# A transformer layer in one block: routing of the experts in three stages, the first expert's tiles beside the last group's routing

## The diff under test

Both attentions and the mixture of experts become one block; the expert stage's buffers are put over attention's. The first expert's weights are loaded during the last head of self-attention; its gate and up weights are split in there on VectorE and ScalarE, and the first group's transposes stand before attention's last product. The table of slots is read in three stages: after two groups (columns of the first tile), after three (tiles two and three), and after four (the rest). To make a column final early, the first expert's count is raised to at least 128 after two groups and 384 after three. The first three tiles' products are placed between the last group's routing steps. One half of the one-hots goes to GpSimd. The softmax weights are stored in three parts. The spare rows of the output stand before the tokens.

The diff, cut to its core:

```diff
-NSLOT = 46
+NSLOT = 48
+HEAD = 3
 # self_attention, ScalarE and VectorE, steps of the last head
+            if round_gate_up:
+                act.wait_ge(qk_full, 5 * (i + 1))
+                round_gate_up(0, 0, range(2 * g - 2, 2 * g - 1))
             outputs_high(i, ot_hi)
+            if round_gate_up:
+                round_gate_up(0, 0, range(2 * g - 1, 2 * g))
...
+            if gate_up_low:
+                gate_up_low(0, 0, range(2 * g - 2, 2 * g - 1))
+                copy_qk(i + 1, [2])
+                gate_up_low(0, 0, range(2 * g - 1, 2 * g))
+                copy_qk(i + 1, [3])
+                copy_qk(i + 1, [4])
+                normalise3(g - 1)
 # self_attention, TensorE
-                project_out(i, kvh, [1])
+                project_out(i, kvh, [1, 2])
                 values(i + 1)
-                project_out(i, kvh, [2, 3])
+                project_out(i, kvh, [3])
...
+            turn_tokens, rest = following["tensor"](pe)
+            turn_tokens(0)
             project_out(LAST, KVH - 1, range(GT), last=True)
+            rest()
 # mixture_of_experts, GpSimd
+        pool.wait_ge(con_in, 16)
+        for g in (0, 1):
+            pool.wait_ge(located, g + 1)
+            one_hots(pool, g, 1, hot_pool)
...
+        pool.wait_ge(slot_done, 1)
+        gather(0, 2 * SOME)
+        pool.wait_ge(located, 3)
+        one_hots(pool, 2, 1, hot_pool)
...
+        pool.wait_ge(slot_done, 2)
+        following(1, 3 * SOME)
+        pool.wait_ge(located, 4)
+        one_hots(pool, 3, 1, hot_pool)
+        following(2, 3 * SOME)
...
+        pool.wait_ge(weight_out[2], 16)
+        pool.wait_ge(slot_done, 3)
+        pool.wait_ge(table_done, 1)
...
+        following(3)
+        scatter(0)
 # mixture_of_experts, TensorE, after the routing of groups 0 to 3
+            invert(2)
+            turn_inputs(0)
+            pe.wait_ge(gu_lo, CH_GU)
+            project_gate(0, 0)
+            project_up(0)
+            turn_inputs(1)
             rank_tokens(3)
+            project_gate(1, 0)
+            turn_activations(1)
+            project_up(0)
+            turn_inputs(2)
             invert(3)
+            pe.wait_ge(dn_lo, CH_DN)
+            project_down(1, 0)
+            following(2, 0, 0)
 # mixture_of_experts, VectorE
+        def at_least_so_many(g, n):
+            chain(dve.tensor_scalar(earlier[:, (g + 1) * SOME, 0:1], earlier[:, (g + 1) * SOME, 0:1], float(n), None, ALU.max))
+        def rows_of_slots(g, part):
+            dve.wait_ge(inverted, g + 1)
+            if g == 1:
+                chain(dve.tensor_copy(taken[:, :], slots))
+            else:
+                chain(dve.tensor_tensor(taken[:, :], taken[:, :], slots, ALU.add))
+            chain(dve.tensor_scalar(unused[:, part], taken[:, part], 0.0, spare, ALU.is_ge, ALU.mult))
+            dve.scalar_tensor_tensor(slot_row[:, part], taken[:, part], float(TOK + P), unused[:, part], ALU.add, ALU.add).then_inc(slot_done, 1)
...
+            pick(0)
+            locate(0)
+            down_low(0, 0)
+            pick(1)
+            below_top(EARLY)
+            combine(EARLY, 1)
+            locate(1)
+            at_least_so_many(1, P)
+            rows_of_slots(1, slice(0, 1))
+            pick(2)
+            below_top(MID)
+            combine(MID, 2)
+            locate(2)
+            at_least_so_many(2, HEAD * P)
+            dve.wait_ge(rms_done, 2)
+            pick(3)
+            below_top(LATE)
+            rows_of_slots(2, slice(1, HEAD))
             inputs_low(0)
             capture(0)
+            cubic(0)
+            times_gate(0)
+            gelu(0)
+            inputs_low(1)
+            activate(0, 0)
+            capture(1)
+            locate(3)
+            activations_low(1)
+            cubic(1)
+            times_gate(1)
+            gelu(1)
+            inputs_low(2)
+            activate(1, 0)
+            capture(2)
+            rows_of_slots(3, slice(HEAD, E * COLS))
+            tables()
+            combine(LATE, 3)
+            following(2, 0, 0)
+            gate_up_low(1, 1, range(CH_GU))
```

More of the change, by code:

```diff
@@ new lines, in mixture_of_experts, with sem, row_of @@
+    EARLY, MID, LATE = slice(0, 2 * SOME), slice(2 * SOME, 3 * SOME), slice(3 * SOME, NT)
+    put = mem["place"]
+    def sem(name):
+        return mem["stack"].enter_context(nc.semaphore("moe_" + name))
+    def row_of(where, skip, *made):
+        out = []
+        for name, shape, dt in made:
+            out.append(put("moe_" + name, shape, dt, at=where, skip=skip))
+            skip += (int(np.prod(shape[1:])) + 7) // 8 * 8
+        return out
+    gu_raw = put("moe_gu_raw", [P, NP2, D], at="raw")
@@ new lines, in mixture_of_experts @@
+    dn_raw = put("moe_dn_raw", [P, KC, D], at="raw", skip=NP2 * D)
+    con, zero, rw, power, stats, mean_sq, inv_rms, earlier = row_of(
+        "raw", 3 * KC * D, ("con", [P, RC["end"]], F32), ("zero", [P, D + E], F32), ("rw", [P, KC, E], F32), ("power", [P, NT], F32),
+        ("stats", [P, SOME, 6], F32), ("mean_sq", [P, NT], F32), ("inv_rms", [P, NT], F32), ("earlier", [P, NT + 1, E], F32))
+    iota_e, threshold, tri = (con[:, RC[n]:RC[n] + w] for n, w in (("iota_e", E), ("threshold", NT), ("tri", E * E)))
@@ new lines, in mixture_of_experts @@
+    xnt = put("moe_xnt0", [P, KC, D], at="out_hi"), put("moe_xnt1", [P, KC, D], at="out_lo")
+    hots = put("moe_hots", [P, 4 * TOPK, D], F32R, at="wo_hi")
+    logit_t = (poly, inner)
+    turn = mem["turn"]
+    gate, up, down, logits_even = (mem["core"][:, k, :] for k in range(4))
+    logits = (logits_even, down)
+    logits_t = (gate, up)
+    ranks = mem["proj"][:, 0, 0:2 * SOME * E].rearrange("p (a t e) -> p a t e", a=2, t=SOME)
+    slots = mem["proj"][:, 1, 0:E * COLS]
+    con_in, rw_in, zeroed, zero_out = sem("con_in"), mem["rw_in"], sem("zeroed"), sem("zero_out")
@@ new lines, in mixture_of_experts @@
+    slot_done, table_done = sem("slot_done"), sem("table_done")
+    shifted, exp_done, weight_done = sem("shifted"), sem("exp_done"), sem("weight_done")
+    weight_out = [sem(f"weight_out{n}") for n in range(3)]
+    gu_in, dn_in = ([sem(f"{n}_in{c}") for c in range(k)] for n, k in (("gu", CH_GU), ("dn", CH_DN)))
+    gu_hi, gu_lo, dn_hi, dn_lo = sem("gu_hi"), sem("gu_lo"), sem("dn_hi"), sem("dn_lo")
+    picked, gathered, placed, added = sem("picked"), sem("gathered"), sem("placed"), sem("added")
@@ new lines, in mixture_of_experts, with normed_tile, group, row_hot @@
+    pe_hold, act_hold, dve_hold, pool_hold, sp_hold = mem["holds"]
+    def normed_tile(t):
+        return x_sb[:, t, :] if t < FIRST else xn_last[:, t - FIRST, :]
+    def group(g):
+        return slice(g * SOME, (g + 1) * SOME)
+    def row_hot(g, j):
+        return hots[:, 2 * (g % 2) + j, :].rearrange("p (t m) -> p t m", m=P)
+    def slot_hot(g, j):
+        return hots[:, 2 * TOPK + 2 * (g % 2) + j, :].rearrange("p (t s) -> p t s", s=E * COLS)
+    def one_hots(eng, g, j, made):
+        at_least(eng, inverted, g - 1)
+        for t in range(SOME):
+            at = g * SOME + t
+            eng.tensor_scalar(row_hot(g, j)[:, t, :], iota_p, row[:, j, at:at + 1], None, ALU.is_equal).then_inc(made, 1)
+            eng.tensor_scalar(slot_hot(g, j)[:, t, :], iota_c, col[:, j, at:at + 1], token[:, at:at + 1],
+                              ALU.is_equal, ALU.mult).then_inc(made, 1)
@@ L1172, in expert, with over_tiles, end_of @@
+    def over_tiles(eng, first, following):
+        def end_of(e):
+            return eng.value_load(table[0:1, bass.ds(END_AT + e, 1)], min_val=2, max_val=NSLOT - 2)
+        def expert(e, u):
+            zeroth = isinstance(e, int) and e == 0
+            if zeroth:
                 stop = end_of(e)
-                with eng.Fori(begin + 1, stop) as s:
+                with eng.Fori(HEAD, stop) as s:
                     following(s, e, u)
                 return stop
-            expert(0, 0)
@@ new lines, in expert, with sync, load, load_gate_up @@
+            begin = end_of(e - 1)
+            first(begin, e, u)
+            stop = end_of(e)
+            with eng.Fori(begin + 1, stop) as s:
+                following(s, e, u)
+            return stop
+        eng.wait_ge(table_done, 1)
+        expert(0, 0)
+        with eng.Fori(0, E // 2 - 1) as k:
+            for u in (1, 0):
+                expert(2 * k + (1 if u else 2), u)
+        return expert(E - 1, 1)
+    def sync(sp):
+        def load(raw, sem, first_piece, chunk):
+            part = slice(chunk * CH, (chunk + 1) * CH)
+            sp.dma_start(raw[:, part, :], experts[bass.ds(first_piece + chunk * CH, CH)].rearrange("n p d -> p n d")
+                         ).then_inc(sem[chunk], 16)
+        def load_gate_up(e):
+            for chunk in range(CH_GU):
+                if not isinstance(e, int) or e > 0:
+                    sp.wait_ge(gu_lo, CH_GU * (e - 1) + chunk + 1)
+                    sp.sem_inc(sp_hold, 1)
+                load(gu_raw, gu_in, e * (3 * KC), chunk)
```

(213 more changed lines are left out.)

795 lines of the change are left out of this document (290 added, 505 removed).

## What the kernel has to compute

```python
x = x + cross_attention(layernorm(x), ctx_512)        # x: 64 x 32 tokens, width 512, float32
x = x + self_attention(layernorm(x))                  # 16 heads, 4 key/value heads
x = x + moe(layernorm(x))

def moe(x):                                           # 2048 tokens, E = 8 experts, top 2
    router_input = x * rsqrt(mean(x**2) + 1e-6) * rsqrt(512) * router_scale
    logits = router_input @ router_logits             # 512 x 8
    probs, choices = softmax(logits), top_k(logits, 2)
    weights = probs / sum(probs of the chosen two)
    for expert e, over the tokens that chose it:      # tokens sorted by expert
        out += weight * expert_scale[e] * (gelu(x @ gate[e]) * (x @ up[e])) @ down[e]   # each 512 x 512
```

## Baseline

| | before |
|---|---|
| median of 3 runs, us | 1116.43 (1115.78 to 1118.8) |
| profiled execution, us | 1117.43 |
| its span, us | 1115.7 |
| PE busy | 1038.4 us (93%) |
| DVE busy | 638.7 us (57%) |
| ACT busy | 315.0 us (28%) |
| POOL busy | 138.3 us (12%) |

### Its profile

The page is one execution under the profiler, slowest core; times in us unless marked ns, Lnnn a source line. Parts: engine busy times, 40 slices in busy tenths (PEclk is TensorE's granted clock), DMA queues, the critical chain, the costliest instruction groups (busy, mean ns, idle before and its releaser), DMA issues. The chain is left out here.

```text
span 1115.7 us, 24689 instructions
## 1 busy us (share of the span) xinstructions
PE 1038.4 (93%) x9672; PEld 845.1 (76%) x9673; DVE 638.7 (57%) x1163; ACT 315.0 (28%) x522; POOL 138.3 (12%) x172
## 2 busy tenths in 40 slices
PE   5879999899999999999999998866999999999993
PEld 5768988788888888878888887435878778778782
DVE  4577887664554546443555554786464666465551
ACT  4333344121121112111122111323343445245331
POOL 0000010000000000000000000201333333333331
PEclk9899999999999999999999999977999999999997
DMA  7000030001100110001100110744353664553432
GB/s 259 11 5 8 5 100 2 2 1 58 38 2 2 57 39 1 1 2 57 38 1 1 39 38 13 254 145 151 86 161 61 165 170 92 133 162 57 95 58 37
DMA packets 45122, 72.72 MB, mean 65 GB/s; under 512 B 6400, under 2 KB 14720, under 8 KB 45056
## 3 DMA queue, kind: packets, MB, share of 16 engines
q1 hardware_dynamic: 28544, 43.53, 11.6%
q0 software_dynamic: 7920, 18.76, 9.0%
q10 hardware_dynamic: 8592, 9.44, 2.7%
HBM read 53.56 MB, written 18.16 MB: 64 GB/s over the span
## 5 line engine op out<-in xcount | busy, mean ns | idle before, releaser
L744 PE MATMUL proj<-xt_hi,sa_wq_hi 128*128 128x512 f32 x256 | 101.7, 397 | 0.0
L745 PE MATMUL proj<-xt_lo,sa_wq_hi 128*128 128x512 f32 x256 | 99.8, 390 | 0.3 <-issue 0.3
L746 PE MATMUL proj<-xt_hi,sa_wq_lo 128*128 128x512 f32 x256 | 99.7, 389 | 0.0
L744 PE MATMUL proj<-sa_wo_hi,sa_ot_hi 128*128 128x512 f32 x240 | 96.8, 403 | 0.0
L745 PE MATMUL proj<-sa_wo_lo,sa_ot_hi 128*128 128x512 f32 x240 | 93.6, 390 | 0.0
L746 PE MATMUL proj<-sa_wo_hi,sa_ot_lo 128*128 128x512 f32 x240 | 93.6, 390 | 0.0
L922 DVE TENSOR_TENSOR sa_qt<-proj,consts 128x512 f32<-128x512 f32 x64 | 44.0, 688 | 85.5 <-PE proj L746 85.5
L930 DVE TENSOR_TENSOR x<-proj,x 128x512 f32<-128x512 f32 x64 | 43.6, 682 | 65.7 <-PE proj L746 65.7
L1737 DVE TENSOR_TENSOR moe_at_lo<-moe_turn,moe_at_hi 128x512 fp32r<-128x512 f32 x35 | 24.1, 688 | 84.6 <-ACT moe_at_hi L1492 84.6
L740 POOL TENSOR_TENSOR rstd<-var,rsqrt_power 128x4 f32<-128x4 f32 x3 | 3.3, 1115 | 471.1 <-DVE var L971 471.1
L1386 PE MATMUL moe_gate<-moe_ew,moe_xgt_hi 128*128 128x512 f32 x140 | 57.1, 408 | 4.1 <-DVE moe_half_gelu L1718 2.3
(11 more groups left out here) (247 smaller groups left out, 2381.7 us busy)
## 6 DMA issues: line engine op xcount, KB each, us to landing
moe_gu_raw<-experts_dram SPq DMA_DIRECT2D x32, 512.0 KB, 4.1
moe_dn_raw<-experts_dram SPq DMA_DIRECT2D x16, 512.0 KB, 6.1
out_dram<-x SPq DMA_DIRECT2D x4, 1024.0 KB, 4.3
x<-x_dram SPq DMA_DIRECT2D x1, 3584.0 KB, 14.6
raw<-aq_dram ACTq DMA_DIRECT2D x3, 1024.0 KB, 5.2
raw<-ao_dram ACTq DMA_DIRECT2D x3, 1024.0 KB, 5.2
xn_dram<-x SPq DMA_DIRECT2D x3, 1024.0 KB, 12.4
raw<-xq_dram ACTq DMA_DIRECT2D x4, 256.0 KB, 5.9
```

The lines of the kernel that those rows point to most:

```text
L744: pe.matmul(out, lhs_hi, rhs_hi, start=first, stop=False)
L745: pe.matmul(out, lhs_hi, rhs_lo, start=False, stop=False)
L746: return pe.matmul(out, lhs_lo, rhs_hi, start=False, stop=last)
```

## Measured

Slower: a run takes 2.2% more time than it did.

| | before | after |
|---|---|---|
| median, us | 1116.66 (1115.78 to 1118.8, 4 runs) | 1141.17 (1140.14 to 1142.61, 4 runs) |
| ratio, 95% interval | | 1.0215 (1.0193 to 1.0238) |
| span of the profiled execution, us | 1115.7 | 1140.3 |

The account below looks back on a forecast made before the run. The routing chain was taken as the bound: 57 us without expert work on TensorE. The first gate product comes 11 us earlier, given back by the fourth tile; perhaps 3 to 6 us remain: 1113.5 us, range 1104 to 1123.

Parts of the forecast that it names:

- The tiles ran on at about 9 us each: Expert tiles behind the third: before, its gate began at 782.75 and tiles followed at about 9 us, the fourth near 792.
- GpSimd's half of the one-hots: Routing: the third tile's gather waits behind these and the last group's locate; shorter GpSimd and gather latencies would leave 3 to 6 us.
- The gain is given back: Third and fourth tiles: first gate product 11 us earlier, but late gathers put the fourth's gate at about 794, before near 792.
- Attention should end 1 to 3 us later: End of attention: the first expert's gate and up splits move in, where VectorE already holds TensorE up for 3.23 us.
- The first pick 5 to 6 us behind attention's end: Start of routing: first group picked 5 to 6 us after attention, where it was 10.6; block boundary and statistics tail removed.
- The padding, named as the strongest way to a slower kernel: First expert padded to 384 places may cost one more tile (9 us); with VectorE stalling attention, about 1124; slower 0.26.

## Afterwards

### Why the prediction was wrong

The forecast was 1113.5 us with 1104 to 1123 as its range; the kernel took 1141.17. The main cause is twofold: the order in which the experts' weights are loaded, and the one-hots given to GpSimd. Each is behind about half of the loss of 24.5 us: with both undone and all else as changed, the kernel runs at 0.9995 (0.9975 to 1.0014) of the time before. What was left of the change brought nothing.

- **"The tiles ran on at about 9 us each": the step that failed, a difference put at nothing.** The forecast compared the two kernels at the fourth tile and took the pace behind it as equal, without a reason. It was not equal: from the seventh tile's transposes to those of the 36th the changed kernel took 286.9 us, before 274.8. The change also turned round two lines of the weight loading, so that six pieces of 512 KB leave in one burst of 5 us just ahead of a tile's gather, at five changes of expert. With the order put back alone the stretch took 272.6 us and the kernel 1126.09 us; with the turned order put into the kernel before it took 286.6 us and that kernel 1129.25 us. The lines stood in the whole diff, though not in the part shown here, and the slower way that the forecast named (padding costs a tile, attention stalls) did not hold them.
- **GpSimd's half of the one-hots: the right mechanism, mis-sized.** The forecast had the third tile's gather wait behind them, gave them no figure of its own and only said that shorter latencies of GpSimd would leave a gain; its chain was too short for them. They took 6.1 us in the last group and 8.1 us in the first (one of the eight operations took 2.87 us), 26.3 us in all, and they stand in the chain of the routing and ahead of the third gather. With them on VectorE, where the same work takes 10 us, and so out of GpSimd's queue, the kernel took 1127.4 us and the seventh tile came 11.5 us earlier. The Trainium skill, page "GPSIMD Engine Reference", section 4.1 "Engine selection", says that elementwise work with one input is roughly at line rate on GpSimd; here, at 128 columns, it was 2.6 to 2.7 times slower than on VectorE (756 and 885 ns against 282 and 343), and the measurement decides.
- **"The gain is given back" at the third and fourth tiles: right in the order of the waits, 7 to 10 us short in their size.** Counted from T, the end of attention (here the start of its last product), the forecast had the first gate product at T+43, the third tile's rows at T+65 and the fourth's at T+82. With T at 706.03 they came at 756.04, 780.61 and 798.21, that is T+50, T+75 and T+92. With the one-hots on VectorE (T at 704.60) they came at 750.20, 765.46 and 786.43, that is T+46, T+61 and T+82: the forecast's sum fits the kernel without GpSimd's one-hots. It also has no term for the clock: behind its wait the fourth tile ran at 0.80 of full clock and took 11.3 us and not 9. With one-hots and load order both mended, interleaving the first tiles with the routing took 1116.32 us and finishing the routing first 1115.67 us, so the head start was indeed given back whole.
- **"Attention should end 1 to 3 us later": no cost to be seen.** Its last product starts at 706.03, before at 705.31; in the traces of the five other kernels with the changed attention it starts between 704.54 and 706.39, with the first transposes ahead of it.
- **The first pick 5 to 6 us behind attention's end: right,** 711.91 against 706.03.
- **The padding, named as the strongest way to a slower kernel: no extra tile.** 9672 TensorE products and 35 scatters in both kernels.

A late gather costs more than its wait, for the clock can fall behind it. Before, the waits for gathers at five changes of expert came to 4.5 us and the granted clock stayed at 1.00 behind each; in the changed kernel they came to 9.5 us, and behind four of the five the next 3 us ran at 0.52 to 0.66. The four tiles behind those took 10.7 to 10.9 us each; with the clock kept such a tile took 9.3. Why the gather takes 6.3 us beside the burst and 5.5 us beside the spread loads was not taken apart. The Trainium skill, page "DMA: Bandwidth & Descriptors", section "SWDGE vs HWDGE vs iDMA", says that inside each DMA engine the queues fed by GpSimd's transfers and by the others are separate, and that the engine takes turns between them. By that rule a gather shares the engines with the weight pieces in flight; the traces agree in so far as, at one such change of expert in each, 369 GB/s were moved in the 3.9 us ahead of the late transposes in the changed kernel and 266 GB/s before. No run varied the number of pieces in flight by itself.

At each of the five changes of expert the turned order costs 2.4 us on average when it is put into the kernel before (11.8 us in all), and 2.9 us in the changed kernel (14.3 us in all). How much of it is wait and how much clock differs from one change to the next.

### What to carry to other kernels

Lay the two traces side by side at the same piece of work (here the transposes of tile n) before looking for a cause: a loss that stands in many small waits shows in no slice of the page and in no costly group. When a program is rearranged, the order in which one queue issues loads that wait on different splits is part of the schedule; a load whose buffer is long free should not stand behind one whose buffer is not: here that order cost 11.8 and 14.3 us. And before a share of a serial chain is given to another engine, price it there by a row of that engine: work that takes 2.6 times as long is no help when the chain waits for both halves. Here half of a group's one-hots took GpSimd 6.1 us, and all of them take VectorE 5.0.

### What the runs showed of the hardware

- Short stands of TensorE for a gather in the midst of dense products, and the granted clock behind them. In the changed kernel, stands of 1.89 to 2.00 us were followed four times by 0.52 to 0.66 over the next 3 us, and one of 1.82 us by 1.00. In the kernel before with the turned load order, the clock fell behind stands of 1.91, 2.04 and 2.15 us and stayed at 1.00 behind 1.63 and 1.97 us. It stayed behind all five of 0.7 to 1.2 us in the kernel before. So the length of the stand alone does not tell which; what else decides stays open.
- A GpSimd one-hot operation of 128x128 float32 took 0.6 to 1.1 us, and once 2.87 us, while VectorE split a piece of weights for 2.35 us; the same operations took VectorE 0.28 or 0.34 us on average. Whether the split caused the long one is not shown.
- An indirect gather of one tile took 3.4 to 3.7 us from issue to landing in most tiles, and 6.3 to 6.4 us at each of the five changes of expert in the changed kernel, where four 512 KB pieces of weights were in flight beside it.
